# Two-layer graph attention on 8 cores: the last two output tiles stored by a transfer each

**Trace summary.** How to read it: one execution, slowest core, us unless ns; L and a number is a source line. 1 busy time by engine, 2 the same in 40 slices (tenths; PEclk the granted TensorE clock), 3 DMA queues, 4 the chain that set the end, 5 groups by cost and what they waited for, 6 DMA issues and landing times.

```text
span 157.7 us, 2647 instructions; the slowest of 8 cores (156.3 to 157.7 us)
## 1 busy us (share of the span) xinstructions
PE 146.7 (93%) x932; PEld 93.4 (59%) x932; DVE 107.0 (68%) x239; ACT 95.1 (60%) x184; POOL 75.2 (48%) x86
## 2 busy tenths in 40 slices
PE   5999998999999789999899999999999999999970
PEld 1688877889878456677656354333333434958550
DVE  2164453479956989978697947629878590876973
ACT  3054436705884804028765596989699988958330
POOL 1000400963000952950004979999999400397930
PEclk9999999999999999999999999999999999999996
DMA  5799895000002650522435611425300000001032
GB/s 140 218 306 321 230 343 144 2 0 4 4 0 58 182 161 0 133 69 70 101 89 130 185 38 34 101 67 118 90 0 0 2 0 6 0 4 63 3 116 86
DMA packets 10045, 14.27 MB, mean 90 GB/s; under 512 B 2096, under 2 KB 6064, under 8 KB 10032
## 3 DMA queue, kind: packets, MB, share of 16 engines
q1 hardware_dynamic: 8496, 10.96, 24.1%
q0 software_dynamic: 1536, 3.15, 8.0%
HBM read 6.69 MB, written 1.05 MB: 49 GB/s over the span
## 4 chain that ended last, share of the span: by engine, by line
PE 82%; DVE 7%; ACT 6%; issue 2%; DVEq 0%; POOL 0%; POOLq 0%; ACTq 0%
PE misc L612 11%; PE misc L665 8%; PE misc L645 7%; PE scores L746 7%; PE values L781 7%; PE denominators L781 7%; PE misc L710 5%; PE misc L631 4%; PE scores L547 3%; PE misc L807 3%; PE scores L741 3%; PE denominators L772 2%; PE values L772 2%; PE misc L746 2%; PE misc L698 2%; PE values L555 2%
## 5 line engine op out<-in xcount | busy, mean ns | idle before, releaser
L1126 DVE TENSOR_REDUCE mx<-misc 128x1 f32<-128x512 f32 x64 | 40.0, 682 | 5.2 <-PE misc L710 5.1
L476 POOL DMA_DIRECT2D KS<-K1H x32 | 16.1, 506 | 32.0 <-DVE K1L L1068 32.0
L1270 POOL TENSOR_TENSOR PR<-PR,ADJ 128x1024 f32<-128x1024 f32 x9 | 21.2, 2383 | 14.4 <-ACT PR L925 13.5
L936 ACT ACTIVATE PR<-scores 128x512 f32<-128x512 f32 x36 | 19.6, 598 | 6.3 <-PE scores L746 6.3
L665 PE MATMUL misc<-U,P 128*128 128x257 f32 x64 | 15.0, 385 | 0.8 <-DVE X L1105 0.6
L710 PE MATMUL misc<-K1H,Q1H 32*128 32x512 f32 x64 | 13.7, 495 | 1.7 <-ACT ROWS L898 0.8
L1239 POOL TENSOR_TENSOR XTL<-P,XTH 128x512 fp32r<-128x512 f32 x2 | 3.2, 1624 | 23.8 <-ACT XTH L852 23.8
L665 PEld LDWEIGHTS misc<-U,P 128*128 128x128 f32 x64 | 11.7, 189 | 3.4 <-issue 1.9
L746 PE MATMUL scores<-QS,KS 97*128 97x512 f32 x36 | 13.6, 451 | 0.0
L957 ACT ACTIVATE scores<-ADJ 128x512 f32<-128x512 f32 x24 | 13.5, 610 | 0.1
L1139 DVE TENSOR_TENSOR PR<-PR,ADJ 128x1024 f32<-128x1024 f32 x7 | 8.9, 1305 | 5.5 <-ACT PR L925 4.4
(11 more groups left out here) (178 smaller groups left out, 330.4 us busy)
## 6 DMA issues: line engine op xcount, KB each, us to landing
ADJ<-adj_t SPq DMA_DIRECT2D x2, 1024.0 KB, 12.2
QS<-Q1H SPq DMA_DIRECT2D x32, 64.0 KB, 2.0
KS<-K1H POOLq DMA_DIRECT2D x32, 64.0 KB, 2.0
P<-x_t SPq DMA_DIRECT2D x4, 256.0 KB, 7.4
X<-x SPq DMA_DIRECT2D x2, 512.0 KB, 13.0
QS<-Q1L SPq DMA_DIRECT2D x16, 64.0 KB, 2.0
KS<-K1L POOLq DMA_DIRECT2D x16, 64.0 KB, 2.0
out<-X SPq DMA_DIRECT2D x4, 256.0 KB, 2.3
```

Of the source, the lines that this page charges most:

```text
L476: queue.dma_start(stack[row:row + DK, PER_GROUP * group + h, :].bitcast(F32), src[part, group, :].bitcast(F32)).then_inc(loaded[g][group], ...
L936: act.activation(PR[quad % WEIGHT_BUFFERS][:, h, :], score_bank(g, quad, pair, n)[:], ACT.Exp, scale=SCALE1).then_inc(exp_done, 1)
L1126: dve.tensor_reduce(mx1[g][:, group, h, t:t + 1], misc_bank(g, "max1", group, n)[:], AX.X, ALU.max, negate=True).then_inc(misc_drained["dv ...
L1270: pool.tensor_tensor(w, w, clipped, ALU.mult).then_inc(masked_pool, 1)
```

**Old kernel.**

| | before |
|---|---|
| time, median of 3 runs | 159.95 us (159.45 to 160.04) |
| the profiled execution's own time | 159.55 us |
| its span, slowest core (core 5) | 157.7 us |
| spans of the 8 cores | 156.3 to 157.7 us |
| TensorE busy | 146.7 us (93%) |
| VectorE busy | 107.0 us (68%) |
| ScalarE busy | 95.1 us (60%) |
| GpSimd busy | 75.2 us (48%) |
| stores of the output | 4 of 256 KB, 2.3 us to landing (median) |

**Task.**

```python
# layer 0, one head, masked by the adjacency
q, k = x @ Wq0 + bq0, x @ Wk0 + bk0
s = where(adj == 0, -1e18, q @ k.T / 16)
a = where(adj == 0, 0, softmax(s))
x = layer_norm(x + (a @ x) @ Wc0) * gamma0 + beta0
# layer 1, eight heads of 32 channels
q, k, v = heads(x @ Wq1.T + bq1), heads(x @ Wk1.T + bk1), heads(x @ Wv1.T + bv1)
a = softmax(q @ k.T / sqrt(32) + log(clip(adj, 1e-8)))
out = layer_norm(x + (a @ v) @ Wo1.T + bo1) * gamma1 + beta1
```

**Modification.** The first two tiles of the second graph are stored as a pair, as before. Tile 2 is stored once it is finished, and tile 3 once it is finished, by a transfer of 128 KB each. The wait at the end counts five stores in place of four. The first graph's stores are untouched.

```diff
             def store_finished(g, t):
-                if t % 2:
+                if t >= T // 2:
+                    sp.wait_ge(out_ready[g], t + 1)
+                    sp.dma_start(out[g, P * t:P * (t + 1), :], X[g][:, t, :]).then_inc(out_stored, DMA)
+                elif t % 2:
                     store(g, t // 2)
...
             follow({"ones_row": ones_row, "q1": stack_queries, "mrow1": load_mrow, "output": store, "finish": store_finished})
-            sp.wait_ge(out_stored, B * (T // 2) * DMA)
+            sp.wait_ge(out_stored, (B * (T // 2) + 1) * DMA)
```

**After the run.** New time over old: 0.9978, so close to no change.

| | before | after |
|---|---|---|
| time, median | 159.79 us (20 runs) | 159.36 us (20 runs) |
| ratio of the times | 1 | 0.9978, 95% interval 0.9968 to 0.9989 |
| predicted | | 159.6 us (159.1 to 160.0) |
| profiled: span of the slowest core | 157.7 us | 157.5 us |
| from the end of the last `finish` to the end of the span (the tail), mean of 8 cores | 2.70 us | 2.55 us |

The change saves 0.35 us by the ratio (0.0022 x 159.79; by the interval 0.18 to 0.51 us) and 0.43 us by the medians. Faster, and by less than 0.5%. The tails are worked out from spans given to 0.1 us.

A forecast was written before the change was run, and what follows sets the result against it. The prediction took the last store, overlapped by nothing, to set the end. From 159.95 us it took 0.42 us off for 131 KB fewer at 309 GB/s (perhaps only 0.2, at most 0.5 us), forecasting 159.6 us, range 159.1 to 160.0 us.

The forecast's parts named there:

- all of the last store lies on the path: End of kernel: nothing overlaps the last store, issued at 155.18 us and landing 2.2 us later, so all of it counts.
- the saving is 131 KB at the traced 309 GB/s: Behind the last `finish`: 128 KB moves in place of 256 KB, 0.42 us less; tile 2's data move ahead, 155.5 to 156.0 us.
- the full sum: Total saving claimed at the kernel's end: 0.42 us off, at most 0.5 us and perhaps only 0.2 us, of 159.95 us.
- the second issue is not delayed by the first: SyncE's last two issues: tile 2's (0.37 us) is over by 155.1 us, before tile 3 is ready at 155.15 us.
- the fixed parts stay as they were: Last store: some 0.9 us from issue to first data and 0.3 to 0.4 us behind the last data remain unchanged.
- the descriptors might queue: Rival, last two stores on one ring: second issue or descriptors wait, end about 0.5 us later, 160.4 us; no separate chance given.

**Why the prediction was right.**

**The cause.** The gain is that one of the last two tiles, 128 KB, moves while VectorE still finishes the other, so that 128 KB in place of 256 KB lie behind the last arithmetic. The changed kernel took 0.9978 of the time before (0.9968 to 0.9989), 0.35 us less; with the same two transfers both issued only after the last tile was finished, the time was 159.63 us against 159.64 us, and nothing was left of the gain. With the first of the two tiles not stored at all, the gain was 0.42 us by the ratio (0.9974).

**That all of the last store lies on the path: right.** From the end of the last `finish` to the end of the span, the tail followed the bytes left behind it: 2.70 us with 256 KB, 2.16 us with 128 KB alone, 1.86 us with 16 KB (means of eight cores), and the times followed: 159.64, 159.08 and 158.84 us.

**That the saving is 131 KB at the traced 309 GB/s, 0.42 us, with tile 2's data out of the way of tile 3's: right in size, and a little too much.** With the transfer of tile 3 alone the last data came 1.4 us behind the last `finish` in place of 1.85 us, which is the 0.42 us. With tile 2's transfer ahead they came at 1.5 us, so only about 0.35 us was saved: tile 2's data, expected to be through some 0.85 us behind the last `finish`, moved until about 1.0 us, and at the seam of the two transfers the rate dipped to 127 GB/s. The time fell by 0.35 us by the ratio and by 0.43 us by the medians; the forecast of 159.6 us, 0.35 us under 159.95 us, allowed for less than the full sum.

**That the second issue is not delayed by the first: right for its start.** Both kernels issue the last transfer 0.03 us after the last `finish`. The second of two issues on one queue took 0.42 us against 0.34 us for the same transfer alone. Its data did pay for the shared queue: with the first transfer on ScalarE's queue the last data came some 0.07 us earlier, though the time, 0.9976 of before, was the same within its interval as with both on SyncE's.

**That the fixed parts stay as they were: wrong.** In two traces of the changed kernel the tail was 2.55 and 2.46 us in the mean of eight cores, against 2.70 and 2.71 us: 0.15 and 0.25 us less, not 0.42 us. Some 0.1 us of the missing part is the later data just told. The rest lies between the last data and the landing, a lag taken for a constant 0.3 to 0.4 us. It ran from 0.4 us on some cores to 0.9 us on others, with the pair as one transfer and with two, and was about 0.4 us on all eight cores with the transfer of 128 KB alone, and again with 16 KB. The Trainium skill, page "DMA: Bandwidth & Descriptors", section "Latency and other measured facts", puts most of a transfer's fixed cost down to the round trip that confirms the write in the HBM, and says that it grows with the load there. That lag here is of this kind by its place, behind the last data, and that it was short in the two kernels that stored least agrees, but no run varied the load alone. That it is most of the fixed cost does not hold here: 0.8 to 0.9 us passed from the issue to the first data, and only 0.4 to 0.9 us between the last data and the landing.

**That the descriptors might queue, with the end 0.5 us later: did not happen.** With both transfers issued back to back after the last `finish`, the second's 128 KB followed the first's with no second 0.9 us between them: the rate was 257 GB/s in the first half of the data and 261 GB/s in the second. The time was that of one transfer of 256 KB.

**What stays open.** The timed gain (0.35 us; by the interval 0.18 to 0.51 us) is somewhat above the mean shortening of the tail in the two profiled executions, 0.15 and 0.25 us; the interval holds the second and not the first. The time is set by the slowest core alone. On the average core the gain is nearer to the tail's: the span in the mean of all cores and runs was 157.10 us before (50 runs) and 156.90 us with the change (32 runs), 0.2 us less, and half of what the bytes alone are worth. So the time came close to the forecast partly by luck: the forecast had no lag that varies. Why the lag is 0.4 us or up to 0.9 us, and why cores 6 and 7 had the long one in both traces of the kernel before and in that of the kernel with both transfers issued after the last `finish`, was not found. Whether a queue of its own for each of the last two transfers wins the rest back was not timed side by side with the change.

**What to carry to other kernels.**

Where the last store of a kernel has nothing to hide behind, count the bytes issued after the last arithmetic: here 128 KB of them cost about 0.4 us, of which the change got back 0.2 us on the average core, while some 1.9 us behind the last arithmetic stayed with only 16 KB. Issue each finished piece at once, if its issue (0.34 to 0.42 us here) is over before the next piece is ready, and look whether its data are through as well; splitting without an earlier start gives nothing. A gain of a quarter of a per cent was clear here with 20 runs of each kernel, while 12 runs of the changed one left an interval that reached 1, and a run that takes the early start away again shows its cause better than one trace does.

**What the runs showed of the hardware that was not expected.**

- The lag from the last data of the last store to its landing is not a constant: 0.4 us on one core and 0.8 us on another of the same execution, at the same data pattern. It moved the end of a core's span from 2.2 to 2.6 us behind its last arithmetic. With only 128 KB or 16 KB behind the last arithmetic and nothing shortly ahead it was about 0.4 us on all sixteen cores.
- Two transfers of 128 KB issued 0.4 us apart on one queue had a seam: the rate dipped to 127 GB/s between them, and the last data passed 1.48 to 1.52 us behind the last arithmetic. From two queues there was no dip, and they passed at 1.41 to 1.46 us.
- Two transfers of 128 KB issued back to back took 0.82 us of issue together, the second 0.42 us, against 0.37 us for one of 256 KB and 0.34 us for one of 128 KB alone. From ScalarE's queue one of 128 KB took 0.38 us.
- A store of 16 KB landed in 1.4 to 1.5 us, one of 128 KB alone in 1.7 us, one of 256 KB in 2.1 to 2.7 us.
